# Keys' load issued behind o_t, mask rows placed by GpSimd, first step's parts split earlier, values evacuated by ScalarE

## The chip, the core and the metric

The kernel runs on one core of a Trainium2 chip. The metric is the device time of one execution in microseconds, lower is better. Every time of the kernel before is from three timed runs or from one profiled execution.

## What is computed

Sixteen batches of 256 tokens with 256 features go through four layers, each added to its own input, and each conditioned on a vector of 128 numbers per batch. Cut to what matters:

```python
# layer 0: attention with q = k = v, 16 heads of width 16, float32
kx = modulated_linear(x, s, k_aff_w, k_aff_b, k_w, k_b).reshape(B, N, H, D)
scores = jnp.einsum('bnhd,bnjd->bnhj', kx, kx) / math.sqrt(D)   # heads of ONE token against each other
A = jax.nn.softmax(scores, axis=-1)
out = jnp.einsum('bnhj,bnjd->bnhd', A, kx).reshape(B, N, F)
x = x + modulated_linear(out, s, o_aff_w, o_aff_b, o_w, o_b)
# layer 1: modulated linear, clip to +-256; layer 2: 256 -> 64 -> 256 with relu and per-batch weights
# layer 3: weights decoded from the condition vector, W_dec is (128, 257*30)
```

So for each token a 16x16 matrix of scores is made, softmaxed and applied to the token's 16 head vectors.

## The kernel before, in words

The work is cut into 8 steps of two batches (512 tokens). Everything is written out by hand: each engine has one list of instructions, and the order across engines is set by semaphores alone. A step `s` does attention ("B"), while the layers behind it ("C") run for the step before, and the projection and splitting of keys ("K", "P") and the transposes of x ("X") run for the steps after. Scores are four units `n` of 16 token groups each per step; units 0 and 1 of a step are computed at the end of the step before.

- **TensorE** makes scores (L1019), values (L1035), keys' projection (L997), layer 0's output projection (L1065), layer 1 (L1075), layer 2 and 3 (L1085 to L1116) and transposes (L987).
- **VectorE** subtracts the row maximum (L758, L761), sums rows (L768, L771), transposes 32x32 blocks (L778), copies values out of PSUM into `o_rows` (`o_evacuate`, L790), and splits keys. The keys are float32, the score matmuls bfloat16: `split_high` (L739) casts to `part_h`, GpSimd makes the residue (L490), `split_middle` (L744) and `split_low` (L749) give `part_m` and `part_l`. It also keeps `x_res` (`keep_x`, L730) and modulates the key weights (`prepare_a`, L723).
- **ScalarE** does the exponent (L600), copies the transposed weights onto a block diagonal `diag` (L611, four pieces a unit), evacuates keys (L594), layer 1 (L619), x_t (L577) and out_sb (L667).
- **GpSimd** normalises by the row sums (L483), makes the residue, modulates weights (L496), and in step 0 zeroes `diag` (L555) and scales the decoder's output (L540 to L549), on which `inner_matrices` (L1045, L1047) and, behind it in TensorE's list, the first L1065 wait.
- **SyncE** issues nearly all DMAs, in the order of its list. `spread` (L373) puts each part of the keys into `gram` (12 DMAs of 264 KB a step), stores the keys to DRAM (L356) and loads them back as `keys_v` (L386). `o_t` (L406) is loaded from `o_rows` by four DMAs once all four units of values are evacuated; `load_gates` (L336, L340) and the store of the output (L414) follow.

Two rows of `gram` hold a mask that makes scores of other tokens hugely negative. Both buffers of `gram` get theirs by four small DMAs each (`mask_rows`, L346). The second buffer of `gram` serves as the place for W_dec until `decoder` (L1006) has read it, and `diag`'s memory holds the raw weights until then.

For the set-up, TensorE's list is: transposes of x, of affine and raw weights, `decoder(1)` (L1006, needs VectorE's copy of the first half out of PSUM, L911), style products, `square_sums`, `project_keys` for step 1 (L997), then the scores of step 0.

Of the kernel before, what the change touches and what calls it, by code (L numbers as in the profile page):

```python
# [29 lines left out]
P = 128  # L30
# [28 lines left out]
def cond_resid_kernel(nc, x, cond, ka_w, ka_b, k_w, k_b, oa_w, oa_b, o_w, o_b, w1, b1, la_w, la_b,  # L59
# [30 lines left out]
    with ExitStack() as ctx:  # L90
# [108 lines left out]
        mask_done = sem("mask_done")  # L199
        ld_mask = [sem(f"ld_mask{p}") for p in range(2)]  # L200
# [80 lines left out]

        def steps(eng, body):
# [14 lines left out]
        def _(sp):  # L297
# [52 lines left out]
            def spread(a):  # L350

                evacuated, read, split, stored = 4 * (a.i + 1), CH * (a.i - 1), a.i + 1, 64 * (a.uses + 1)
# [12 lines left out]
                if a.i == 1:  # L365
                    sp.wait_ge(su_u, UCH)
                    mask_rows(1)
# [10 lines left out]
                if start:  # L378
                    for q in range(4):
                        store_keys(q)  # L380

                    sp.wait_ge(su_rows_ev, 3)
                    sp.dma_start(rows_dram, row_sb[0:B, :]).then_inc(st_rows, 16)
                sp.wait_ge(st_keys[a.par], stored)
# [10 lines left out]
            def body(s, stages):  # L395
# [6 lines left out]
                if "B" in stages:  # L402

                    sp.wait_ge(o_ev, CH * (s.i + 1))
                    for t in range(CH):
                        sp.dma_start(o_t[:, :, t].rearrange("p k x g -> p k (x g)"),  # L406
                                     o_rows[32 * t:32 * t + D].rearrange("p h x g -> p h (x g)")).then_inc(ld_o, 16)
                    load_gates(s)
# [23 lines left out]
            sp.wait_ge(mask_done, 2)  # L432
            mask_rows(0)
            sp.wait_ge(part_pads, 3)
            spread(Step(0, 0, 0))
            decoder_out()
# [6 lines left out]
        def _(pool):  # L443
# [109 lines left out]
            residue(Step(0, 0, 0))  # L553
            pool.wait_ge(su_dem, 2)
# [5 lines left out]
        def _(act):  # L560
# [60 lines left out]

            def body(s, stages):
# [21 lines left out]
                if "B" in stages and not ends:  # L644
                    exponent(s, 3)
# [13 lines left out]
                if "B" in stages and not ends:  # L659
                    spread_diagonal(s, 3)  # L660
                if "X" in stages:
                    x_evacuate(following(following(s)))
                if "C" in stages:
# [27 lines left out]
        def _(dve):  # L691
# [89 lines left out]
            def o_evacuate(s, n):  # L781
                k = CH * s.i + n
                dve.wait_ge(av_mm, k + 1)
                if n == 0:
                    wait(dve, ld_o, 64 * s.i)
                    if s.i == 0:
                        dve.wait_ge(st_u, 16 * 5)
                src = psum[:, OB + n % 2, :].rearrange("p (r q h) -> p r q h", r=4, q=4)
                dst = o_rows[:, :, :, n * 4:n * 4 + 4].rearrange("p h (t q) r -> p r q (h t)", t=2)
                dve.tensor_copy(dst, src).then_inc(o_ev, 1)  # L790
# [29 lines left out]
            def body(s, stages):  # L820
# [39 lines left out]
                if "B" in stages and not ends:  # L860
# [3 lines left out]
                    o_evacuate(s, 0)  # L864
                    transpose(s, 3)
                if "B" in stages and not ends:
                    o_evacuate(s, 1)
# [383 lines left out]
```

## Time and profile before

| | us |
|---|---|
| median of 3 runs | 335.21 (329.67 to 338.76) |
| profiled execution, its own time | 327.81 |
| its span, first to last instruction | 326.1 |
| TensorE busy | 248.2 (76%) |
| VectorE busy | 209.5 (64%) |
| ScalarE busy | 160.3 (49%) |
| GpSimd busy | 128.7 (39%) |

Busy shares are averages over a set-up of about 45 us, eight steps, and a tail. No engine is busy all the time, so what ends each wait has to be read stage by stage. Times in rows are microseconds from the span's start.

### The profile page before, as it was taken

The numbers are of one execution on the slowest core, as the hardware profiler recorded it, in microseconds if no ns is written. First come the engines' busy times: TensorE is split into PE (matmuls) and PEld (weight loads), VectorE is DVE, ScalarE is ACT, GpSimd is POOL, SyncE is SP. The second block draws the span as 40 slices with busy tenths as digits, with TensorE's granted clock in tenths as the row PEclk, the third lists the DMA queues.
The fourth block names the chain that finished last, engine by engine and source line by source line (L and its number), as shares of the span: only waits on it lengthen the run. The fifth ranks groups of instructions, "written<-read, shape, count | busy, mean of one in ns | idle before, by whom it ended". The sixth has DMA issues, their size and how long they took to land.

```text
span 326.1 us, 9377 instructions
## 1 busy us (share of the span) xinstructions
PE 248.2 (76%) x3981; PEld 190.8 (59%) x3981; DVE 209.5 (64%) x356; ACT 160.3 (49%) x278; POOL 128.7 (39%) x136
## 2 busy tenths in 40 slices
PE   2859964547489887987989798889799786865773
PEld 1715853326258676766867685767578575633552
DVE  0207366964049986997897799779869972951220
ACT  1513307540336747484755657485748543671021
POOL 8420315240871518152742545171529423440300
PEclk9876895755989999999999999999999995989798
DMA  6985987797698438996997899699979956004301
GB/s 171 390 222 147 221 188 197 166 249 155 119 243 205 146 50 245 224 252 109 284 228 181 195 252 236 129 259 226 235 132 238 251 118 156 4 0 60 119 0 64
DMA packets 62360, 57.60 MB, mean 177 GB/s; under 512 B 27008, under 2 KB 47536, under 8 KB 62190
## 3 DMA queue, kind: packets, MB, share of 16 engines
q1 hardware_dynamic: 62062, 56.78, 73.5%
q8 instruction: 31, 0.51, 0.7%
q0 software_dynamic: 256, 0.22, 0.2%
q14 instruction: 11, 0.09, 0.1%
HBM read 17.79 MB, written 8.92 MB: 82 GB/s over the span
## 4 chain that ended last, share of the span: by engine, by line
PE 35%; SPq 16%; DVE 13%; DMA 13%; issue 10%; ACT 7%; POOL 4%; ACTq 0%; POOLq 0%; DVEq 0%
DMA o_t<-o_rows 10%; PE psum L1065 10%; SPq L299 7%; PE psum L1075 6%; PE psum L1035 6%; ACT diag L611 6%; SPq L406 5%; PE psum L1019 3%; DVE o_rows L790 3%; PE psum L1116 3%; DMA gram<-part_l 3%; SPq L373 3%; PE psum L1085 2%; DVE z L761 2%; DVE row_max L758 2%
## 5 line engine op out<-in xcount | busy, mean ns | idle before, releaser
L611 ACT ACTIVATE diag<-z_t 32x512 f32<-32x512 f32 x128 | 80.2, 626 | 25.5 <-DVE z_t L778 23.0
L483 POOL TENSOR_TENSOR z<-z,row_inv 128x512 f32<-128x512 f32 x32 | 34.3, 1074 | 117.8 <-DVE row_inv L771 117.8
L600 ACT ACTIVATE z<-z 128x512 f32<-128x512 f32 x32 | 20.2, 631 | 73.7 <-DVE z L761 73.7
L1035 PE MATMUL psum<-diag,keys_v 128*16 128x128 f32 x1024 | 36.8, 293 | 18.8 <-ACT diag L611 18.6
L1019 PE MATMUL psum<-gram 98*32 98x32 bf16 x2048 | 38.4, 246 | 14.2 <-DMA gram<-part_l 6.4
L1019 PEld LDWEIGHTS psum<-gram 98*32 98x32 bf16 x2048 | 35.2, 158 | 20.8 <-issue 12.6
L1065 PE MATMUL psum<-o_t,w_mod 128*128 128x256 f32 x128 | 33.2, 418 | 16.7 <-DMA o_t<-o_rows 15.5
L1035 PEld LDWEIGHTS psum<-diag,keys_v 128*16 128x16 f32 x1024 | 28.1, 112 | 27.7 <-ACT diag L611 18.7
L1065 PEld LDWEIGHTS psum<-o_t,w_mod 128*128 128x128 f32 x128 | 26.1, 209 | 23.9 <-DMA o_t<-o_rows 18.1
L790 DVE COPY o_rows<-psum 128x512 f32<-128x512 f32 x32 | 33.5, 1048 | 7.1 <-PE psum L1035 6.6
L997 PE MATMUL psum<-x_t,w_mod 128*128 128x256 f32 x128 | 34.9, 433 | 0.4 <-DVE w_mod L897 0.4
L496 POOL TENSOR_TENSOR w_mod<-w_t,table_c 128x1024 f32<-128x1024 f32 x16 | 30.0, 1898 | 4.9 <-DVE x L807 4.9
L1075 PE MATMUL psum<-x,w_mod 128*128 128x256 f32 x128 | 29.8, 386 | 1.0 <-DVE x L798 1.0
L997 PEld LDWEIGHTS psum<-x_t,w_mod 128*128 128x128 f32 x128 | 27.4, 219 | 5.3 <-issue 0.4
L798 DVE SCALAR_TENSOR_TENSOR x<-psum,table_c,x_res 128x256 f32<-128x256 f32 x32 | 14.0, 479 | 25.6 <-PE psum L1065 24.7
L778 DVE STREAM_TRANSPOSE z_t<-z 128x512 f32<-128x512 f32 x32 | 22.5, 703 | 10.9 <-POOL z L483 10.9
L758 DVE TENSOR_REDUCE row_max<-psum 128x16 f32<-128x512 f32 x32 | 21.4, 669 | 12.6 <-PE psum L1019 12.6
L1075 PEld LDWEIGHTS psum<-x,w_mod 128*128 128x128 f32 x128 | 23.7, 190 | 4.9 <-DVE x L798 1.4
L768 DVE TENSOR_REDUCE row_sum<-z 128x16 f32<-128x512 f32 x32 | 21.7, 679 | 5.9 <-ACT z L600 4.9
L619 ACT ACTIVATE y<-psum,bias,table_c 128x256 f32<-128x256 f32 x32 | 16.3, 558 | 15.0 <-PE psum L1075 14.9
L761 DVE TENSOR_TENSOR z<-psum,row_max 128x512 f32<-128x512 f32 x32 | 22.1, 692 | 1.1
L490 POOL TENSOR_TENSOR rest<-keys,part_h 128x1024 f32<-128x1024 f32 x8 | 17.1, 2134 | 11.3 <-DVE part_h L739 11.3
(115 smaller groups left out, 326.7 us busy)
## 6 DMA issues: line engine op xcount, KB each, us to landing
gram<-part_h SPq DMA_DIRECT2D x48, 264.0 KB, 5.7
gram<-part_m SPq DMA_DIRECT2D x32, 264.0 KB, 7.3
gram<-part_l SPq DMA_DIRECT2D x16, 264.0 KB, 8.0
x_in<-in_x_dram SPq DMA_DIRECT2D x8, 512.0 KB, 5.3
keys_dram<-keys SPq DMA_DIRECT2D x32, 128.0 KB, 5.8
keys_v<-keys_dram SPq DMA_DIRECT2D x8, 512.0 KB, 3.5
o_t<-o_rows SPq DMA_DIRECT2D x32, 128.0 KB, 4.2
out_dram<-out_sb SPq DMA_DIRECT2D x8, 512.0 KB, 4.5
```

The lines of the kernel that those rows point to most:

```text
L299: sp.dma_start(dst, src).then_inc(s, 16)
L483: pool.tensor_tensor(z[:, b], z[:, b], row_inv[:, b, :].unsqueeze(2).to_broadcast([P, GC, 32]), ALU.mult).then_inc(norm_done, 1)
L496: pool.tensor_tensor(w_mod[n][:, :, :, :], w_t[:, n].unsqueeze(1).to_broadcast([P, NB, KC, F]), styles.unsqueeze(3).to_broadcast([P, NB, K ...
L611: act.activation(diag[r, b, :, r], z_t[r, b], ACT.Copy).then_inc(diag_done, 1)
L758: dve.tensor_reduce(row_max[:, b, :], scores, AX_X, ALU.max).then_inc(max_done, 1)
L761: dve.tensor_tensor(z[:, b], scores, row_max[:, b, :].unsqueeze(2).to_broadcast([P, GC, 32]), ALU.subtract).then_inc(z_done, 1)
L790: dve.tensor_copy(dst, src).then_inc(o_ev, 1)
L997: last = mm(pa[:, o, N * b:N * (b + 1)], w_mod[0][:, b, c, o * P:(o + 1) * P], x_t[:, c, N * b:N * (b + 1)], start=(c == 0), stop=(c == KC ...
L1019: last = mm(psum[32 * q:32 * q + 32, SC + n % 2, 32 * g:32 * g + 32], left[:, :, q * G + grp], right[:, :, q * G + grp], start=True, stop= ...
L1035: last = mm(psum[32 * c:32 * c + D, OB + n % 2, P * r:P * (r + 1)], keys_v[:, s.par, :, c * GC + n * 4 + r], diag[:, n % 2, c * 4 + r, :], ...
L1065: last = mm(rest_banks(c)[:, o, N * b:N * (b + 1)], w_mod[1][:, b, k, o * P:(o + 1) * P], src, start=(k == 0), stop=(k == KC - 1))
L1075: last = mm(rest_banks(c)[:, o, N * b:N * (b + 1)], w_mod[2][:, b, k, o * P:(o + 1) * P], x1[:, k, N * b:N * (b + 1)], start=(k == 0), sto ...
```

## The change

Four edits, independent of each other in the code:

1. `spread` no longer ends with the load of `keys_v`; a new `load_values` does it, and in a step it is issued behind the four `o_t` DMAs and ahead of the gates.
2. The mask rows of the first `gram` buffer are copied by GpSimd (two copies onto two partitions, 8192 bfloat16 each) behind its first residue, not by SyncE's DMAs; those of the second buffer are issued by SyncE right behind the first `spread`, not inside the second. GpSimd's zeroing of `diag` now waits for the two copies.
3. VectorE's `split_middle` and `split_low` of step 0 stand right behind `split_high`, ahead of the permuting copies of the output weights.
4. In all steps but the last, the four evacuations of values (128x512 float32 from PSUM, written with a step of 64 elements) are made by ScalarE: units 0 and 1 behind layer 1, unit 2 behind the fourth piece of the diagonal, unit 3 behind x_t.

```diff
@@ SyncE: spread, load_values, a step's body
-                if a.i == 1:
-                    sp.wait_ge(su_u, UCH)
-                    mask_rows(1)
...
                     sp.dma_start(rows_dram, row_sb[0:B, :]).then_inc(st_rows, 16)
+                    sp.wait_ge(mask_done, 2)
+                    sp.wait_ge(su_u, UCH)
+                    mask_rows(1)
+            def load_values(a):
+
+                read, stored = CH * (a.i - 1), 64 * (a.uses + 1)
                 sp.wait_ge(st_keys[a.par], stored)
                 wait(sp, av_mm, read)
                 sp.dma_start(keys_v[:, a.par, :, :], keys_dram[a.par].rearrange("q j t d g -> (q j t) d g"))\
...
+                if "P" in stages:
+                    load_values(following(s))
+                if "B" in stages:
                     load_gates(s)
...
-            sp.wait_ge(mask_done, 2)
-            mask_rows(0)
             sp.wait_ge(part_pads, 3)
             spread(Step(0, 0, 0))
+            load_values(Step(0, 0, 0))
@@ GpSimd
             residue(Step(0, 0, 0))
+            pool.wait_ge(r1_done, 1)
+            for side in range(2):
+                wait(pool, mask_placed, side)
+                rows = mask[96:98, side, :].rearrange("p (t n) -> p t n", t=NB)
+                pool.tensor_copy(gram[96:98, 0, side, :, :, 0:N], rows.unsqueeze(1).to_broadcast([2, H, NB, N]))\
+                    .then_inc(mask_placed, 1)
+            pool.wait_ge(mask_placed, 2)
             pool.wait_ge(su_dem, 2)
             pool.memset(diag[:, :, :, :], 0.0).then_inc(diag_zero, 1)
@@ ScalarE
+            def o_evacuate(s, n):
+
+                k = CH * s.i + n
+                act.wait_ge(av_mm, k + 1)
+                if n == 0:
+                    wait(act, ld_o, 64 * s.i)
+                    if s.i == 0:
+                        act.wait_ge(st_u, 16 * 5)
+                act.activation(o_rows_of(n), values_of(n), ACT.Copy).then_inc(o_ev, 1)
...
                 if "B" in stages and not ends:
+                    o_evacuate(s, 0)
+                    o_evacuate(s, 1)
                     exponent(s, 3)
...
                     spread_diagonal(s, 3)
+                    o_evacuate(s, 2)
                 if "X" in stages:
                     x_evacuate(following(following(s)))
+                if "B" in stages and not ends:
+                    o_evacuate(s, 3)
@@ VectorE
             split_high(first)
+            split_middle(first)
+            split_low(first)
             dve.wait_ge(ld_w, 16 * 4)
@@ TensorE, scores
-                    pe.wait_ge(ld_mask[0], 16 * 2 * NB)
+                    pe.wait_ge(mask_placed, 2)
```

How it moves instructions is shown at three places. First SyncE's queue from the second `spread` (for step 1) into the rest of step 0. In the names, `um_pad` and `ybias` are the decoder's results being loaded back. Before:

```order
L356 DMA keys_dram<-keys 16x32x64 x2
L346 DMA gram<-mask 2x16x256 x4
L373 DMA gram<-part_h 16x8x1056 x6
L373 DMA gram<-part_m 16x8x1056 x4
L356 DMA keys_dram<-keys 16x32x64 x2
L373 DMA gram<-part_l 16x8x1056 x2
L386 DMA keys_v<-keys_dram 128x1024
L326 DMA um_pad<-u_dram 128x16x30 x2
L329 DMA ybias<-u_dram 30x8x1 x2
L406 DMA o_t<-o_rows 128x2x128 x4
```

And now:

```order
L365 DMA keys_dram<-keys 16x32x64 x2
L379 DMA gram<-part_h 16x8x1056 x6
L379 DMA gram<-part_m 16x8x1056 x4
L365 DMA keys_dram<-keys 16x32x64 x2
L379 DMA gram<-part_l 16x8x1056 x2
L335 DMA um_pad<-u_dram 128x16x30 x2
L338 DMA ybias<-u_dram 30x8x1 x2
L418 DMA o_t<-o_rows 128x2x128 x4
L398 DMA keys_v<-keys_dram 128x1024
```

The mask left the stretch, and the load of `keys_v`, with its wait for the stores of the keys, went from ahead of the decoder's loads to behind `o_t`.

Second, VectorE in the set-up, from `split_high` on. Before:

```order
L739 CAST part_h<-keys 128x4x256
L906 COPY y<-diag 128x256 x2
L730 TENSOR_SCALAR x_res<-x_t,biases 128x512 x2
L911 COPY o_rows<-psum 128x1024
L913 COPY z<-psum 128x256
L915 TENSOR_SCALAR z<-psum 128x256
L744 CAST part_m<-rest 128x4x256
L749 TENSOR_TENSOR part_l<-rest,part_m 128x4x256
L723 TENSOR_SCALAR w_mod<-w_t,table_a 128x256 x4
```

And now, followed by GpSimd's list around the new copies at the same time of the program:

```order
L775 CAST part_h<-keys 128x4x256
L780 CAST part_m<-rest 128x4x256
L785 TENSOR_TENSOR part_l<-rest,part_m 128x4x256
L935 COPY y<-diag 128x256 x2
L766 TENSOR_SCALAR x_res<-x_t,biases 128x512 x2
L940 COPY o_rows<-psum 128x1024
L942 COPY z<-psum 128x256
L944 TENSOR_SCALAR z<-psum 128x256
L759 TENSOR_SCALAR w_mod<-w_t,table_a 128x256 x4
```

```order
L491 DMA b_dec_t<-in_L_cond_b_dec_dram 128x30 x2
L504 TENSOR_TENSOR rest<-keys,part_h 128x1024
L572 COPY gram<-mask 2x32x256 x2
L576 MEMSET diag 128x4096
L497 TENSOR_TENSOR z<-z,row_inv 128x512 x2
```

The two splits moved ahead of the copies `y<-diag`, `x_res` and `o_rows<-psum`, and GpSimd has two copies of 8192 elements between its residue and its memset.

Third, ScalarE in a step from layer 1's evacuation to the next step's exponent. Before:

```order
L619 ACTIVATE y<-psum,bias,table_c 128x256 x4
L600 ACTIVATE z<-z 128x512
L651 ACTIVATE act<-psum 128x256
L611 ACTIVATE diag<-z_t 32x16x32 x4
L657 ACTIVATE y<-psum,table_c 128x256
L611 ACTIVATE diag<-z_t 32x16x32 x4
L577 ACTIVATE x_t<-psum 128x1024
L667 ACTIVATE out_sb<-psum 128x512 x2
```

And now:

```order
L640 ACTIVATE y<-psum,bias,table_c 128x256 x4
L651 ACTIVATE o_rows<-psum 128x4x4x32 x2
L621 ACTIVATE z<-z 128x512
L684 ACTIVATE act<-psum 128x256
L632 ACTIVATE diag<-z_t 32x16x32 x4
L690 ACTIVATE y<-psum,table_c 128x256
L632 ACTIVATE diag<-z_t 32x16x32 x4
L651 ACTIVATE o_rows<-psum 128x4x4x32
L598 ACTIVATE x_t<-psum 128x1024
L651 ACTIVATE o_rows<-psum 128x4x4x32
L703 ACTIVATE out_sb<-psum 128x512 x2
```

Four copies joined ScalarE's list: two ahead of the exponent of unit 3, one on either side of x_t.

## Rows read from the trace of the kernel before

**Rows 1.** Chain that ended last, steps 3 to 4: start, us, engine or DMA, line.

```profile
173.97 1.06 PE psum L1035 x32
175.05 1.09 DVE o_rows L790
176.16 0.61 SPq L406
178.56 4.85 DMA o_t<-o_rows
183.46 3.73 PE psum L1065 x16
```

**Rows 2.** Timeline of ScalarE, step 3: start, us, operation, count, [idle before, releaser].

```profile
166.81 0.63 ACT L600 ACTIVATE z<-z 128x512 f32<-128x512 f32 x1 [3.29 <-DVE z L761]
...
170.72 2.57 ACT L611 ACTIVATE diag<-z_t 32x512 f32<-32x512 f32 x4
174.09 1.03 ACT L577 ACTIVATE x_t<-psum 128x1024 f32<-128x1024 f32 x1 [0.80 <-DVE x_res L730]
```

**Rows 3.** Timeline of GpSimd, set-up, step 1 and step 3.

```profile
6.03 1.20 POOL L466 TENSOR_SCALAR_AFFINE_SELECT mask<-mask 2x512 bf16<-2x512 bf16 x2
...
19.88 2.12 POOL L490 TENSOR_TENSOR rest<-keys,part_h 128x1024 f32<-128x1024 f32 x1 [8.20 <-DVE part_h L739]
38.30 3.51 POOL L555 MEMSET diag<- 128x4096 f32 x1 [16.30 <-PE psum L978]
...
82.09 0.21 POOL L540 TENSOR_TENSOR table_c<-ybias,b_dec_c 128x8 f32<-128x8 f32 x1 [13.15 <-DMA ybias<-u_dram]
...
157.11 0.88 POOL L507 TENSOR_TENSOR w_down<-down_sb,down_row 128x128 f32<-128x128 f32 x2
...
169.54 3.75 POOL L496 TENSOR_TENSOR w_mod<-w_t,table_c 128x1024 f32<-128x1024 f32 x2
```

**Rows 4.** Timeline of VectorE, set-up and step 3.

```profile
26.13 1.22 DVE L911 COPY o_rows<-psum 128x1024 f32<-128x1024 f32 x1
...
34.10 0.18 DVE L920 COPY table_c<-style 128x32 f32<-128x32 f32 x1
...
39.40 2.45 DVE L923 TENSOR_SCALAR table_c<-style 128x32 f32<-128x32 f32 x1
...
172.41 1.56 DVE L730 TENSOR_SCALAR x_res<-x_t,biases 128x512 f32<-128x512 f32 x2
```

**Rows 5.** Timeline of TensorE, set-up to step 1.

```profile
30.70 1.97 PE L1006 MATMUL psum<-gram,cond_t 128*32 128x512 f32 x16
...
38.07 5.18 PE L997 MATMUL psum<-x_t,w_mod 128*128 128x256 f32 x16
45.81 2.31 PE L1019 MATMUL psum<-gram 98*32 98x32 bf16 x128 [2.56 <-DMA gram<-part_l]
...
75.77 2.28 PE L1019 MATMUL psum<-gram 98*32 98x32 bf16 x128 [5.21 <-issue]
...
88.11 2.85 PE L1045 MATMUL psum<-x,gcols 128*128 128x480 f32 x4 [4.41 <-POOL x L549]
```

**Rows 6.** SyncE's DMA queue, first and second spread.

```profile
25.10 2.84 SPq L346 DMA_DIRECT2D gram<-mask  x4
...
57.70 5.26 SPq L373 DMA_DIRECT2D gram<-part_h  x6
...
67.51 1.30 SPq L373 DMA_DIRECT2D gram<-part_l  x2
74.16 0.35 SPq L386 DMA_DIRECT2D keys_v<-keys_dram  x1
```

**Rows 7.** Windows of 2 us: length, busy of PE, PEld, DVE, ACT, POOL, then granted clock, DMA share, GB/s.

```profile
24.00:26.00 2.00, 1.45 (x8) 0.00 (x0) 1.34 (x4) 0.00 (x0) 0.00 (x0) 0.50 0.86 253
...
32.00:34.00 2.00, 2.00 (x15) 1.11 (x10) 1.04 (x5) 0.01 (x1) 0.00 (x0) 1.00 1.07 239
...
64.00:66.00 2.00, 0.28 (x8) 0.23 (x12) 1.72 (x4) 1.62 (x3) 1.81 (x2) 0.75 1.07 204
```

**Rows 8.** Page, DMA issues: count, KB each, median us from issue to landing.

```profile
keys_v<-keys_dram SPq DMA_DIRECT2D x8, 512.0 KB, 3.5
```

More of the change, by code:

```diff
@@ L199, in cond_resid_kernel @@
         mask_done = sem("mask_done")
+        mask_placed = sem("mask_placed")
         ld_mask = [sem(f"ld_mask{p}") for p in range(2)]
@@ L280, in by_batch, with values_of, o_rows_of @@
             return m[:, :, :].rearrange("p k (t n) -> p k t n", t=NB)
+        def values_of(n):
+            return psum[:, OB + n % 2, :].rearrange("p (r q h) -> p r q h", r=4, q=4)
+        def o_rows_of(n):
+            return o_rows[:, :, :, n * 4:n * 4 + 4].rearrange("p h (t q) r -> p r q (h t)", t=2)
         def steps(eng, body):
@@ L350, in spread @@
             def spread(a):
-                evacuated, read, split, stored = 4 * (a.i + 1), CH * (a.i - 1), a.i + 1, 64 * (a.uses + 1)
+                evacuated, read, split = 4 * (a.i + 1), CH * (a.i - 1), a.i + 1
                 sp.wait_ge(keys_ev, evacuated)
@@ L784, in o_evacuate @@
                 if n == 0:
[L785 to L790, printed above, removed]
+                    dve.wait_ge(o_ev, k)
+                    dve.wait_ge(ld_o, 64 * s.i)
+                dve.tensor_copy(o_rows_of(n), values_of(n)).then_inc(o_ev, 1)
             def add_l0(c, o):
@@ L863, in body @@
                     row_sums(s, 3)
-                    o_evacuate(s, 0)
                     transpose(s, 3)
-                if "B" in stages and not ends:
-                    o_evacuate(s, 1)
-                    o_evacuate(s, 2)
                 if ends:
@@ L875, in body @@
                     prepare_a(following(a))
-                if "B" in stages and not ends:
-                    o_evacuate(s, 3)
                 if "S" in stages:
@@ L915, in _ @@
             dve.tensor_scalar(aff_t[:, 2, :], psum[:, 1, 0:F], GAIN, None, ALU.mult).then_inc(su_aff, 1)
-            split_middle(first)
-            split_low(first)
             prepare_a(following(first))
```

## The prediction, on record before the changed kernel was run

> **What bounds the kernel now.** I read the chain that ended last first. In a steady step it runs round a loop: the last unit's value matmuls end, VectorE evacuates them (175.05, 1.09 us), SyncE issues the four `o_t` loads from 176.16 on, the last of them lands 4.85 us after its issue, and TensorE starts L1065 at 183.46 [rows 1]. So the evacuation of unit 3 is the one VectorE copy of the four that stands on the path. Then the timelines by engine. Steady steps are about 29.6 us long; step 1 is about ten longer and the first score matmul starts only at 45.81, so the set-up is where time lies. There the scores of step 0 wait 2.56 us for the last part of `gram`, though TensorE was done with L997 at 43.25 (38.07 + 5.18) [rows 5]. SyncE's queue shows why: its parts stand behind four mask DMAs of 2.84 us together, and the parts of step 1 start at 57.70 [rows 6]. In step 1 TensorE waits 4.41 us for GpSimd's `u_scaled` (88.11) [rows 5], and GpSimd had been idle 13.15 us until the decoder's result landed at 82.09 [rows 3], because SyncE stood at the load of `keys_v` until 74.16 before it could issue the decoder's loads [rows 6].
>
> **Mask rows of step 0, and parts split earlier.** On SyncE this takes 2.84 us off the path [rows 6]: `gram`'s last part would land at about 43, and the scores could start at TensorE's own 43.3, a gain of 2.5 (45.81 - 43.3) [rows 5]. But the work went to GpSimd: two copies of 8192 elements a partition. No row has such a copy. The nearest single-input rows are the memset of 4096 elements in 3.51 us, 0.86 ns each, and the two selects of 512 in 1.20 us, 1.17 ns each with their fixed cost; the two-input residue took 2.12 us for 1024, 2.07 ns [rows 3]. So a copy is between 7.0 and 17.0 us; I take 0.9 ns, 7.4 us, since it has one input. The Trainium skill, GPSIMD Engine Reference, Performance versus the Vector engine, puts a one-input body at 1.03 cycles an element, by which a copy would be an estimated 7.0 us.
>
> They start at 22.0, right behind the residue (19.88 + 2.12) [rows 3], and what I weigh most is what VectorE does meanwhile. While GpSimd's memset ran, 38.30 to 41.81 [rows 3], a VectorE operation on a 128x32 tile that started at 39.40 took 2.45 us and ended at 41.85, where its like took 0.18; and `keep_x` at 172.41 took 1.56 us for two copies, ending 0.7 after GpSimd's w_mod ended at 173.29 [rows 3, 4]. So some VectorE operations between SBUF tiles wait for a GpSimd instruction to end. The Trainium skill, SBUF, Who interferes with whom, says the same as a rule (copies, casts and scalar operations between SBUF tiles, and operations with two SBUF inputs, are shut out for the whole of the other's instruction, and the first to issue wins); by it a copy onto two partitions locks out as much as one onto 128, which no row here shows.
>
> Order of events then: `split_middle` wakes at 22.0 with GpSimd and runs 0.7 us; copy 1 from 22.7 to 30.1; `split_low` 1.2 us, 30.1 to 31.3; copy 2 to 38.7; `keep_x` 0.9; then L911, 1.22 us, ends at 40.8. Before it ended at 27.35 [rows 4], and TensorE came to `decoder(1)` at 30.70 [rows 5]. So `decoder(1)`, style products, square sums and L997 move by 10.1 (40.8 - 30.7), and L997 ends at 53.4 instead of 43.25. TensorE has idled more by then, and it came back from idling at the lower clock (0.50 in 24 to 26, 1.00 in 32 to 34) [rows 7]; L997 took 5.18 where as many matmuls take 3.73 at the full clock [rows 1, 5], and I add 1.5 for that (bounds 0 and 5). Scores start at 54.9: 9.1 later than before, not 2.5 earlier.
>
> **How much of that reaches the end.** Step 0 itself keeps its length, 25 us. The parts for step 1 were late before because SyncE's queue was: they started at 57.70 [rows 6]. Now VectorE's last copies of the decoder's output move with the square sums by 11.6, so `decoder_out` is issued from about 56, and behind it, x_in and two stores, the parts start at 63.2 (+5.5). From there the DMA engines are full (share 1.07) [rows 7], and the last part lands at 81.2 instead of 75.7. Then edit 1 pays: SyncE ends the parts at 74.3, and has no wait of 5.35 us (68.81 to 74.16) for `keys_v` [rows 6], so the decoder's loads go out at 74.3, about as before. In the DMA engines they stand behind parts landing at 81.2, but no longer behind the 512 KB of `keys_v`. Before, the result came 6.4 us after the last part (82.09 against 75.7); without the load's share of its 3.5 us [rows 8], about 2.4, it comes 4.0 after, at 85.2: 3.1 later. `u_scaled`, inner matrices and the first L1065 follow one to one, and `o_t`, issued by 84, lands in time. So of 9.1 us some 6 are given back, and **the set-up and step 1 cost +3.1**; with copies of 7.0 and no cost of clock it is +0.8, and each further microsecond of a copy adds two.
>
> **The second buffer's mask rows**, moved to SyncE behind the first spread, cost 2.84 us there while SyncE would wait for `decoder_out`'s copies anyway: nothing. If those copies come earlier, it is on the queue, but it also leaves the second spread.
>
> **Values on ScalarE, steps 0 to 6.** VectorE loses four copies of about 1.05. That is no gain: the transpose of unit 3 waits for GpSimd anyway, and `keep_x`, now first behind it at 170.3, meets GpSimd's w_mod (169.54 to 173.29) [rows 3] and ends no sooner than about 174. Unit 0 and 1 fall into ScalarE's idle 3.29 us ahead of the exponent at 166.81 [rows 2]: the values end at about 164.6 and 165.4, so two copies fit if each takes up to 1.1. Unit 2 follows the diagonal at 173.29, then x_t (1.03, needs `keep_x`), then unit 3 at 175.05 at the earliest. What one takes on ScalarE no row shows: the exponent over 512 columns takes 0.63 [rows 2], but VectorE's copy took 1.09 with this scattered writing [rows 1] and 1.22 for 1024 contiguous columns [rows 4], so writing costs it nearly double. Between 0.6 and 1.05 I take 0.9, nearer the row with the same pattern. Then: unit 2 to 174.2, x_t to 175.2, unit 3 to 176.1, where VectorE ended at 176.14. So **0 per step**; with 0.6 it is -0.3, with 1.05 and its queueing +0.3. The out_sb copies and the next exponent behind it have 1.5 us or more of room.
>
> **keys_v behind o_t, steady steps.** Its issue takes 0.35 [rows 6]; the gates and parts move back by that. `o_t` itself comes no sooner: SyncE had `keys_v` out 1.7 us before it had to issue `o_t`. GpSimd's L507 at 157.11 follows its residue without waiting for the gates [rows 3]; gates later by up to 1 us would shift its five small operations into VectorE's splits and adds, which are on the path to the diagonal. I put 0, bounds 0 and +0.5 a step.
>
> **Sum.** 326.1 + 3.1 + 0 = 329.2 for the span, 330.9 for the profiled execution (which had 1.7 around its span): 1.009 times 327.81. On the median of 335.21 shown, that is 338.
>
> **Rivals.**
> (a) *GpSimd's copies don't hold VectorE up*, because they touch two partitions, or VectorE's operations slip in. For it: the stall rows are of 128-partition operations. Against: the stall looks like one for whole instructions. Then scores start at 43.3 (-2.5); the second spread starts at 53.0 (2.84 less ahead of it, and 1.83 less waiting), its last part lands at 71.0, the decoder's result at 75.0, and TensorE's 88.11 becomes 81.0. That is -7.1: span 319.0, 328 on the median, 2.2% faster.
> (b) *The copies are slow*, like a two-input operation: at 1.5 ns an element a copy takes 12.3, two add 9.8 more: span 339.0, 348; at 2.07 ns some 358. Decides from about 9 us a copy, where the change is 2% slower. For it: broadcast and many short rows; against: both one-input rows.
> (c) *Steady steps lose*: ScalarE's scattered copy takes 1.05 or more, so that the exponent of unit 3 and then the diagonal come late, or the gates collide with VectorE's splits: +0.8 in six steps, span 334.0, 343.
> (d) *Step 0 and 1 take nothing of the delay* because no queue was really late: +9.1, 344. I count it with (b).
>
> **How the numbers follow.** Forecast 0.50, (a) 0.20, (b) with (d) 0.12, (c) 0.18. The forecast's own range is 334 to 341. The range for 8 in 10 reaches to (a) at the low end and beyond (c) into the short end of (b): 326 to 346. Under 2% a measurement of this kernel can hardly tell a change (its three runs lie 2.7% apart). Faster by over 2% is most of (a) and little else, 0.17; slower by over 2% is (b), (d), more than half of (c) and the forecast's tail, 0.28; within 2%, 0.55.
>
> **What would show it.** Right: two GpSimd copies of 7 to 8 us from 22 on; `split_low` or `keep_x` of VectorE lasting several microseconds and ending with a copy; `decoder(1)` near 41 and scores of step 0 near 54; but the decoder's result on GpSimd only about 3 us later than 82.09. ScalarE's o_rows copies of 0.9, `o_t` issued as before. Wrong: VectorE working through 22 to 31 with its usual durations, scores near 43; copies of over 9 us; or the exponent of unit 3 behind a copy instead of VectorE.

## The result, and the profile after

| | median, us | kernel before on the same chip, us | ratio, 95% interval |
|---|---|---|---|
| changed kernel | 337.28 (331.16 to 344.83, 20 runs) | 334.60 (20 runs) | 1.015 (1.009 to 1.021) |
| the same kernel, a second time | 337.37 (333.72 to 341.67, 12 runs) | 334.30 (17 runs) | 1.019 (1.011 to 1.027) |

The change makes the kernel slower, by 0.8 to 0.9% in the medians and by 1.5 to 1.9% in the ratios. A ratio, here and in the table of the experiments, leaves out runs counted as disturbed, those over 1.5% above the fastest of their kernel, so it can hang on few runs (two of experiment 10; of the kernel before beside experiments 5 to 8, one of 17 is counted undisturbed). By the means of all runs the loss is 0.6 and 0.9%. So the size is known only as 0.6 to 1.9%. The forecast was 338, 0.9% slower. The profiled execution of the changed kernel took 338.41 us with a span of 336.6, against 327.81 and 326.1 before; about half of that distance will turn out to lie in two steps at TensorE's lower clock.

First GpSimd's and VectorE's timelines of the changed kernel in the set-up (start, duration, engine, line, operation, and in brackets the idle time ahead and what ended it). They answer to [rows 3, 4].

```profile
20.43 2.12 POOL L504 TENSOR_TENSOR rest<-keys,part_h 128x1024 f32<-128x1024 f32 x1 [8.84 <-DVE part_h L775]
22.62 15.48 POOL L572 COPY gram<-mask 2x8192 bf16<-2x8192 bf16 x2
49.90 3.52 POOL L576 MEMSET diag<- 128x4096 f32 x1 [11.80 <-PE psum L1005]
```

```profile
22.59 0.69 DVE L780 CAST part_m<-rest 128x1024 bf16<-128x1024 f32 x1 [2.31 <-POOL rest L504]
23.31 7.92 DVE L785 TENSOR_TENSOR part_l<-rest,part_m 128x1024 bf16<-128x1024 f32 x1
31.15 7.46 DVE L935 COPY y<-diag 128x256 f32<-128x256 f32 x2
38.53 0.87 DVE L766 TENSOR_SCALAR x_res<-x_t,biases 128x512 f32<-128x512 f32 x2
39.33 1.21 DVE L940 COPY o_rows<-psum 128x1024 f32<-128x1024 f32 x1
```

The two copies take 7.53 and 7.89 us, the second from 30.21 on. VectorE's third split, elsewhere 1.22 us, ends 1.1 us after the first copy does. The first of its next two copies takes 7.18 us and ends with GpSimd's second copy; the two took 0.65 us together in experiment 10. What TensorE does meanwhile, to be read beside [rows 5]:

```profile
38.67 1.12 PE L988 MATMUL psum<-ident,y 128*128 128x128 f32 x4 [11.62 <-DVE y L935]
40.59 3.63 PE L1033 MATMUL psum<-gram,cond_t 128*32 128x512 f32 x16
49.63 3.70 PE L1024 MATMUL psum<-x_t,w_mod 128*128 128x256 f32 x16
53.26 2.26 PE L1046 MATMUL psum<-gram 98*32 98x32 bf16 x128
98.32 3.69 PE L1092 MATMUL psum<-o_t,w_mod 128*128 128x256 f32 x16 [1.21 <-DVE um_pad L849]
```

The scores of step 0 start at 53.26 instead of 45.81, 7.45 later, but the first output projection (L1092, L1065 in the kernel before) at 98.32 instead of 94.50, only 3.8 later. SyncE's queue shows what step 1 gives back; it answers to [rows 6], and the last row is GpSimd's add that waits for the decoder's result [rows 3].

```profile
62.67 4.53 SPq L379 DMA_DIRECT2D gram<-part_h  x6
67.24 2.92 SPq L379 DMA_DIRECT2D gram<-part_m  x4
70.21 1.46 SPq L365 DMA_DIRECT2D keys_dram<-keys  x2
71.71 1.36 SPq L379 DMA_DIRECT2D gram<-part_l  x2
73.11 7.81 SPq L335 DMA_DIRECT2D um_pad<-u_dram  x2
80.97 1.82 SPq L338 DMA_DIRECT2D ybias<-u_dram  x2
82.83 3.95 SPq L418 DMA_DIRECT2D o_t<-o_rows  x4
87.23 0.79 SPq L398 DMA_DIRECT2D keys_v<-keys_dram  x1
```

```profile
85.93 0.21 POOL L554 TENSOR_TENSOR table_c<-ybias,b_dec_c 128x8 f32<-128x8 f32 x1 [7.87 <-DMA ybias<-u_dram]
```

The wait ahead of `keys_v` is gone, and `um_pad` is issued right behind the last part. But its two issues now take 7.81 us where they took 2.84 [rows 6]: a wait for stored keys has become a slow issue while the DMA engines are still full (DMA share 1.10, 229 GB/s from 73 to 81).

A steady step, ScalarE's timeline of the changed kernel, to be read beside [rows 1, 2]:

```profile
138.81 2.00 ACT L651 ACTIVATE o_rows<-psum 128x512 f32<-128x512 f32 x2 [1.08 <-PE psum L1062]
145.08 2.57 ACT L632 ACTIVATE diag<-z_t 32x512 f32<-32x512 f32 x4
147.68 1.09 ACT L651 ACTIVATE o_rows<-psum 128x512 f32<-128x512 f32 x1
148.55 1.07 ACT L598 ACTIVATE x_t<-psum 128x1024 f32<-128x1024 f32 x1
149.51 1.19 ACT L651 ACTIVATE o_rows<-psum 128x512 f32<-128x512 f32 x1
```

The group of all 28 such copies has a mean of 1113 ns, against 1048 for VectorE's 32 in the kernel before; the forecast had 0.9 us. Unit 3's copy starts only when x_t is done and ends at 150.70. Its values had been ready at 149.34 (TensorE's last values of the step, 148.26 and 1.08 us), so a VectorE copy of 1.05 would have ended about 150.4. VectorE, without the four copies, is held instead in `keep_x`, which took 1.56 us in step 3 before [rows 4], behind GpSimd's w_mod:

```profile
144.75 3.51 DVE L766 TENSOR_SCALAR x_res<-x_t,biases 128x512 f32<-128x512 f32 x2
```

### The profile page after: what moved, and what is told of

Same layout as the page of the kernel before. It is cut to its first block, busy times and chain, and to the rows that moved or that the text cites. A ratio compares the mean times of both kernels' runs of the same rounds, so it can differ in the third digit from the quotient of the medians.

```text
span 336.6 us, 9377 instructions
## 1 busy us (share of the span) xinstructions
PE 249.5 (74%) x3981; PEld 191.9 (57%) x3981; DVE 210.2 (62%) x328; ACT 187.3 (56%) x306; POOL 144.9 (43%) x138
## 4 chain that ended last, share of the span: by engine, by line
PE 35%; DVE 15%; ACT 15%; issue 13%; DMA 11%; SPq 6%; POOL 4%; ACTq 0%; DVEq 0%; POOLq 0%
PE psum L1092 10%; DMA o_t<-o_rows 10%; ACT diag L632 8%; SPq L418 5%; PE psum L1102 5%; ACT o_rows L651 3%; PE psum L1062 3%; DVE y L935 2%; PE psum L1046 2%; DVE z L797 2%; DVE row_max L794 2%; PE psum L1112 2%; PE psum L1024 2%; DVE x L840 2%; PE psum L1014 1%
## 5 line engine op out<-in xcount | busy, mean ns | idle before, releaser
L1092 PE MATMUL psum<-o_t,w_mod 128*128 128x256 f32 x128 | 36.4, 448 | 21.4 <-DMA o_t<-o_rows 20.2
L1092 PEld LDWEIGHTS psum<-o_t,w_mod 128*128 128x128 f32 x128 | 28.4, 227 | 29.6 <-DMA o_t<-o_rows 22.8
L651 ACT ACTIVATE o_rows<-psum 128x512 f32<-128x512 f32 x28 | 29.7, 1113 | 7.5 <-PE psum L1062 7.3
L510 POOL TENSOR_TENSOR w_mod<-w_t,table_c 128x1024 f32<-128x1024 f32 x16 | 31.3, 1976 | 4.9 <-DVE x L840 4.9
L1024 PE MATMUL psum<-x_t,w_mod 128*128 128x256 f32 x128 | 33.1, 416 | 0.0
L1024 PEld LDWEIGHTS psum<-x_t,w_mod 128*128 128x128 f32 x128 | 26.1, 210 | 4.2
L766 DVE TENSOR_SCALAR x_res<-x_t,biases 128x512 f32<-128x512 f32 x16 | 25.4, 1629 | 0.0
L640 ACT ACTIVATE y<-psum,bias,table_c 128x256 f32<-128x256 f32 x32 | 16.2, 557 | 14.8 <-PE psum L1102 14.8
```

The costliest lines, as they stand in the source:

```text
L510: pool.tensor_tensor(w_mod[n][:, :, :, :], w_t[:, n].unsqueeze(1).to_broadcast([P, NB, KC, F]), styles.unsqueeze(3).to_broadcast([P, NB, K ...
L651: act.activation(o_rows_of(n), values_of(n), ACT.Copy).then_inc(o_ev, 1)
L766: dve.tensor_scalar(x_res[:, a.par, c, :], x_t[:, c, :], biases[:, 4, c:c + 1], 2.0, ALU.add, ALU.mult)\
L1024: last = mm(pa[:, o, N * b:N * (b + 1)], w_mod[0][:, b, c, o * P:(o + 1) * P], x_t[:, c, N * b:N * (b + 1)], start=(c == 0), stop=(c == KC ...
L1092: last = mm(rest_banks(c)[:, o, N * b:N * (b + 1)], w_mod[1][:, b, k, o * P:(o + 1) * P], src, start=(k == 0), stop=(k == KC - 1))
```

## The experiments

Starts of the first output projection are from one profiled execution each; two executions of one kernel differ by 0.9 (98.32 and 99.20), and two of one set-up by 1.6 (94.50 before, 92.93 in experiment 5). The interval is that of the ratio.

| | what | first output projection | median / before on the same chip | ratio, interval |
|---|---|---|---|---|
| | before | 94.50 | | 1 |
| | changed | 98.32, 99.20 | 337.28 / 334.60 | 1.015 (1.009 to 1.021) |
| 1 | changed, mask rows by SyncE | 91.71 | 331.78 / 335.65 | 0.988 (0.976 to 1.001) |
| 2 | changed, mask copies in 16 pieces | 89.10 | 326.12 / 335.65 | 0.978 (0.968 to 0.988) |
| 3 | changed, values by VectorE | 97.90 | 335.73 / 335.65 | 1.001 (0.994 to 1.008) |
| 4 | changed, keys_v ahead of o_t | 98.94 | 340.54 / 335.65 | 1.019 (1.006 to 1.031) |
| 5 | before, values by ScalarE | 92.93 | 336.95 / 336.61 | none |
| 6 | as 2, values by VectorE | 88.12 | 328.06 / 336.61 | 0.970 (0.963 to 0.976) |
| 7 | mask rows by GpSimd's queue, values by VectorE | 88.72 | 328.73 / 336.61 | 0.978 (0.971 to 0.986) |
| 8 | changed, memsets in place of copies | 94.09 | 334.32, one run / 336.61 | none |
| 9 | changed again | 99.20 | 337.37 / 334.30 | 1.019 (1.011 to 1.027) |
| 10 | before, edits 1 and 3 | 89.88 | 329.40 / 334.30 | 0.976 (0.966 to 0.985) |
| 11 | as 7, values by ScalarE | 89.40 | 327.38 / 334.30 | 0.980 (0.974 to 0.986) |
| 12 | as 6, keys_v ahead of o_t | 89.49 | 329.90 / 334.30 | 0.987 (0.982 to 0.993) |

### 1. Mask rows of step 0 by SyncE again

```diff
+            sp.wait_ge(mask_done, 2)
+            mask_rows(0)
             sp.wait_ge(part_pads, 3)
             spread(Step(0, 0, 0))
...
-                pool.tensor_copy(gram[96:98, 0, side, :, :, 0:N], rows.unsqueeze(1).to_broadcast([2, H, NB, N]))\
-                    .then_inc(mask_placed, 1)
```

> The changed kernel, with the mask rows of step 0 placed by four loads of SyncE ahead of the first spread, as before; GpSimd copies nothing, all else stays changed. Theory (the two GpSimd copies shut VectorE out and so delay decoder(1)): VectorE's third split takes about 1.2 us instead of 7.92, TensorE's 11.6 us of idle time at the second weight transposes is gone, the first scores start at about 45 to 46, the first L1092 at about 94 or earlier; some 3 to 5 us faster than the changed kernel, 0.99 to 1.00 of the kernel before. Rival (VectorE's long operations come from their own new place behind the first split): the long operations and scores near 53 stay, time within 1 us of the changed kernel.

The third split takes 1.23 us, `decoder(1)` starts at 30.77 and the scores at 45.83. Against the changed kernel the first output projection comes 6.6 us earlier, more than the 3 to 5 expected, and the median relative to before falls from 1.008 to 0.988. The long VectorE operations belong to GpSimd's copies, not to the splits' new place.

### 2. The same copies in sixteen pieces

```diff
-            for side in range(2):
-                wait(pool, mask_placed, side)
+            for k in range(16):
+                side, h = k // 8, 2 * (k % 8)
+                wait(pool, mask_placed, k)
...
-                pool.tensor_copy(gram[96:98, 0, side, :, :, 0:N], rows.unsqueeze(1).to_broadcast([2, H, NB, N]))\
+                pool.tensor_copy(gram[96:98, 0, side, h:h + 2, :, 0:N], rows.unsqueeze(1).to_broadcast([2, 2, NB, N]))\
                     .then_inc(mask_placed, 1)
```

> The changed kernel, with each of GpSimd's two mask copies cut into eight of 1024 elements a partition; the same bytes by the same engine. If a VectorE operation waits for the end of one GpSimd instruction: no VectorE operation between 22 and 40 us takes over about 2 us, decoder(1) comes back to about 31, the first scores wait for GpSimd's last piece at about 39 to 43, the first L1092 at 90 to 94; 4 to 8 us faster than the changed kernel. Rival (VectorE is held by the traffic as such, whatever its portions): the sum of VectorE's delays stays near 15 us, scores near 53, time as the changed kernel.

VectorE's and GpSimd's timelines of this kernel:

```profile
23.95 1.94 DVE L786 TENSOR_TENSOR part_l<-rest,part_m 128x1024 bf16<-128x1024 f32 x1
25.82 2.36 DVE L936 COPY y<-diag 128x256 f32<-128x256 f32 x2
28.10 2.45 DVE L767 TENSOR_SCALAR x_res<-x_t,biases 128x512 f32<-128x512 f32 x2
30.47 1.20 DVE L941 COPY o_rows<-psum 128x1024 f32<-128x1024 f32 x1
```

```profile
23.26 19.26 POOL L573 COPY gram<-mask 2x1024 bf16<-2x1024 bf16 x16
42.58 3.53 POOL L577 MEMSET diag<- 128x4096 f32 x1
```

GpSimd needs 19.26 us for what took 15.48, yet each VectorE operation waits for the end of one piece at most: the copies and `keep_x` take 1.22 to 1.27 us each while the pieces take 1.07 to 1.12, `decoder(1)` starts at 31.73, and the scores at 44.16. What VectorE lost was not the bytes but whole instructions. By engine time this is the dearest way to place the mask, and it is one of the fastest kernels: 2.2% under the kernel before, 2.8% in medians. Against the changed kernel that is more than the 4 to 8 us expected.

### 3. Values by VectorE again

```diff
                     row_sums(s, 3)
+                    o_evacuate(s, 0)
                     transpose(s, 3)
+                if "B" in stages and not ends:
+                    o_evacuate(s, 1)
+                    o_evacuate(s, 2)
```

(and unit 3 behind `prepare_a`, as before; ScalarE's four calls are gone)

> The changed kernel, with the values of steps 0 to 6 evacuated by VectorE at its old places. Theory (a ScalarE copy takes 1.1 us, and the unit 3 copy leaves 0.25 to 0.3 us later than VectorE's would): 1.5 to 2 us faster than the changed kernel, 1.009 of the kernel before. Rival (the step period is set elsewhere, and the two slow steps of the changed kernel are what it lost): within 0.5 us of the changed kernel. Second rival (with four copies fewer VectorE had gained elsewhere): 1 to 3 us slower.

The median relative to before falls from 1.008 to 1.000, and its interval (0.994 to 1.008) lies below both of the changed kernel's (from 1.009 and 1.011). The set-up is that of the changed kernel (scores at 53.12, first output projection at 97.90), so what there is comes from the steps or from chance. That set-up alone would be 3.4 us, 1.0% over the kernel before, and the interval of 3 ends below it: this one time does not fit the account, and no run shows why.

### 4. keys_v ahead of o_t again

```diff
                 if "P" in stages:
                     spread(following(s))
+                    load_values(following(s))
...
-                if "P" in stages:
-                    load_values(following(s))
```

> The changed kernel, with the load of keys_v back at the end of each spread, ahead of o_t. Theory (edit 1 helps only step 1, by taking SyncE's wait for the stored keys and 512 KB out of the way of the decoder's loads): the decoder's result reaches GpSimd's table_c 2 to 8 us later than 85.93, the first L1092 1 to 6 us later, steady steps unchanged; 1 to 5 us slower than the changed kernel. Rival (keys_v behind o_t costs each steady step 0.2 to 0.5 us by its late gates, and gives nothing in step 1): 1 to 3 us faster.

SyncE's queue and GpSimd's add in this kernel:

```profile
71.72 1.30 SPq L379 DMA_DIRECT2D gram<-part_l  x2
78.98 0.35 SPq L398 DMA_DIRECT2D keys_v<-keys_dram  x1
79.37 2.98 SPq L335 DMA_DIRECT2D um_pad<-u_dram  x2
82.41 2.68 SPq L338 DMA_DIRECT2D ybias<-u_dram  x2
85.13 3.71 SPq L419 DMA_DIRECT2D o_t<-o_rows  x4
```

```profile
86.76 0.21 POOL L553 TENSOR_TENSOR table_c<-ybias,b_dec_c 128x8 f32<-128x8 f32 x1 [8.69 <-DMA ybias<-u_dram]
```

The parts are issued at the same time as in the changed kernel (71.72 against 71.71). With `keys_v` ahead, SyncE waits until 78.98 and issues `um_pad` 6.3 us later, and still the result comes only 0.83 us later: the issues that took 7.81 now take 2.98. By this pair edit 1 is worth 0.8 us there, not 2.4: the DMA share is 1.00 from 73 to 79 here and 1.10 in the changed kernel, so an early `um_pad` joins transfers that already fill the engines. One pair is little where two executions of one kernel differ by 0.9. Over all fourteen profiles the result comes 13.3 to 14.6 us after the issue of the last part in the ten with edit 1 (mean 13.9), and 14.1 to 15.0 in the four without (mean 14.6); from the issue of the first part the means are 22.9 and 24.2. So edit 1 gives 0.7 to 1.3 us.

### 5. Values by ScalarE in the kernel before

```diff
+            def o_evacuate(s, n):
...
+                act.activation(o_rows_of(n), values_of(n), ACT.Copy).then_inc(o_ev, 1)
```

(edit 4 as in the change, nothing else)

> The kernel before with one edit alone: ScalarE evacuates the values of steps 0 to 6. Theory (a copy takes 1.1 us on ScalarE, the last copy of a step leaves about 0.3 us later): 1.004 to 1.008 of the kernel before, set-up unchanged, first L1065-like matmul of project_o at 94 to 95, each undisturbed step 0.2 to 0.4 us longer. Rival (the 1.4 per cent that the changed kernel lost to its variant with VectorE come from more steps at TensorE's lower clock, because TensorE idles longer in each): 1.010 or more, with more of the project_o groups at 5.4 us. Second rival (nothing): 1.000 to 1.003.

336.95 against 336.61, 0.1% apart, 12 and 17 runs, without an interval. A loss of 1% from this edit alone is not seen; one of 0.3% could not be.

### 6 and 7. Both repairs

6 joins the edits of 2 and 3. In 7 the loads of the mask rows are issued by GpSimd:

```diff
+            pool.wait_ge(mask_done, 2)
+            for side in range(2):
+                for t in range(NB):
+                    pool.dma_start(gram[96:98, 0, side, :, t, 0:N],
+                                   mask[96:98, side, N * t:N * (t + 1)].unsqueeze(1).to_broadcast([2, H, N]))\
+                        .then_inc(ld_mask[0], 16)
```

> The changed kernel with both repairs: the mask copies in sixteen pieces, and VectorE evacuating the values. Theory (the two losses add): set-up as in the kernel with pieces (first project_o at about 89), steady steps 0.3 us shorter: 0.965 to 0.975 of the kernel before. Rival (the pieces' gain already holds the steady one): 0.978 as with pieces alone.

> The changed kernel, VectorE evacuating the values, and the mask rows of step 0 loaded by four transfers that GpSimd's queue issues as soon as the mask is made (about 8 us), not by SyncE and not copied. Theory: no VectorE operation between 20 and 40 us is held up, the last part of gram lands at about 43, scores of step 0 start at TensorE's own 40 to 44, first project_o at 87 to 90: 0.960 to 0.975 of the kernel before. Rival (the short packets delay the input loads behind which they stand): the first matmuls come 1 to 3 us later, and so does all else: 0.975 to 0.985.

Both do it: scores at 43.53 and 43.00, the first output projection at 88.12 and 88.72, 3.0 and 2.2% under the kernel before, 2.5 and 2.3% in medians. 7 lies outside its expected 0.960 to 0.975, in the range of its rival. In 7 the four issues took 2.62 us of GpSimd's time from 7.53 on; the second x_in transposes started at 26.66, and at 27.40 in experiment 11, the other kernel with these loads. In the twelve kernels or executions without them they started between 24.23 and 26.47. So the two latest of fourteen are these two, which speaks for a delay of the input loads (1.5 us between the means), though `decoder(1)`, at 28.99 and 29.73, is not later than in 10 (29.63). The rows of 7 show no held VectorE operation between 20 and 36 us. In 6 GpSimd's memset of `diag` catches a small VectorE copy on the way to the decoder's stores:

```profile
41.90 3.62 DVE L945 COPY table_c<-style 128x32 f32<-128x32 f32 x1
```

### 8. Memsets in place of the copies

```diff
-                pool.tensor_copy(gram[96:98, 0, side, :, :, 0:N], rows.unsqueeze(1).to_broadcast([2, H, NB, N]))\
-                    .then_inc(mask_placed, 1)
+                pool.memset(gram[96:98, 0, side, :, :, 0:N], 0.0).then_inc(mask_placed, 1)
```

> The changed kernel, with GpSimd's two mask copies replaced by memsets of the same two-partition tiles to zero: the mask's values are left out, and GpSimd reads nothing. If VectorE's two-input operation waits only for a GpSimd instruction that reads: split_low takes 1.2 us at 23.3 and ends at about 24.5, and the single-input copy to y still waits for a memset's end. If VectorE waits for any GpSimd instruction: split_low again lasts until the first memset ends. Memsets of 8192 elements at 0.43 to 0.86 ns each: 3.5 to 7 us. One look, no timing.

```profile
21.99 14.33 POOL L571 MEMSET gram<- 2x8192 bf16 x2
```

```profile
21.96 7.50 DVE L778 CAST part_m<-rest 128x1024 bf16<-128x1024 f32 x1 [2.31 <-POOL rest L504]
29.50 1.23 DVE L783 TENSOR_TENSOR part_l<-rest,part_m 128x1024 bf16<-128x1024 f32 x1
30.64 6.11 DVE L933 COPY y<-diag 128x256 f32<-128x256 f32 x2
```

This time the memset began as the second split did, and that cast was held for 7.50 us. The third split, with two inputs, then ran at its usual 1.23 us in the middle of the second memset (29.2 to 36.3), and the single-input copy behind it was held until that memset's end. So the operation with two SBUF inputs waited for a GpSimd instruction that reads, as the copies of the change do, and not for one that only writes; single-input copies waited for both. The Trainium skill, SBUF — State Buffer, Who interferes with whom, states that a VectorE instruction with two SBUF inputs contends with a GpSimd instruction that reads SBUF and not with one that only writes it. The trace agrees: 7.92 us against the copies, 1.23 against the memsets.

### 9. The changed kernel a second time

> The changed kernel itself, on the chip of the next three. Theory: 1.005 to 1.015 of the kernel before. Its trace, taken a second time, tells what belongs to the kernel and what to the single execution: VectorE's two long operations of 7.9 and 7.5 us, the first project_o near 98.3 and ScalarE's copies of 1.1 us should come again; the number of steps in which the project_o matmuls take 5.4 us instead of 3.7 may differ.

Copies of 15.48 us together, VectorE operations of 7.92 and 7.47, ScalarE's copies of 1098 ns, the first output projection at 99.20: these belong to the kernel. The output projections of 5.3 us or more again number four of eight, but two of them are now 6.72 and 5.95.

### 10 to 12. Parts of the change

10 is the kernel of 1 with VectorE evacuating, that is, edits 1 and 3 alone (with them the second buffer's mask rows move). 11 is 7 with ScalarE evacuating. 12 is 6 with `keys_v` ahead, by the diff of 4.

> The kernel before with edits 1 and 3 alone: keys_v behind o_t, the splits of step 0 early, and the second buffer's mask rows behind the first spread; the mask rows of step 0 by SyncE's loads, values by VectorE. Theory (these two are the part of the change that gains, in the set-up): the decoder's result at about 79, first project_o at 91 to 92, 2 to 3 us under the kernel before: 0.985 to 0.995. Rival (the first project_o comes early but keys_v behind o_t costs each steady step 0.3 or more): 0.995 to 1.005.

> The changed kernel with the mask rows of step 0 loaded from GpSimd's queue; values stay with ScalarE. It differs from the seventh kernel only in who evacuates. Theory (ScalarE's last copy leaves 0.3 us later in six steps): about 2 us slower than the seventh, 0.980 to 0.987 of the kernel before. Rival (where VectorE has the splits, the engine makes no difference to the end): 0.975 to 0.980.

> The kernel of pieces with values on VectorE, and keys_v back ahead of o_t: of the change, only the mask rows by GpSimd (in pieces) and the early splits are left. It differs from the sixth kernel only in edit 1. Theory (in step 1 edit 1 gives 0.8 us, as the decoder's result came 0.8 us later without it, since the DMA engines are full in either case; in steady steps nothing): 0.5 to 1.5 us slower than the sixth, 0.970 to 0.980. Rival (late gates cost the steady steps): 1 to 3 us faster than the sixth, 0.960 to 0.967. Second rival (edit 1 is worth over 2 us in step 1): 0.98 or more.

10 gains 4.6 us by the first output projection, which starts at 89.88 where 91 to 92 was expected, and 2.4% in the ratio, which rests on two runs, but 1.5% in medians. Against 3, which differs from it only in how the mask rows of step 0 get there, it is 8.0 us ahead at that point. 11 and 7 are equal within their intervals, and so are 2 and 6 nearly; where the set-up is repaired, who evacuates can't be told from the times. 12 is slower than 6, with intervals apart, and its 0.987 lies in the range of the second rival, which had edit 1 at over 2 us. In 12 the result came 14.8 us after the issue of the last part (61.10 to 75.90), in 6 it was 13.3 (64.11 to 77.42): 1.5 us for edit 1. Yet at 75.90 kernel 12 was ahead, since its small VectorE copy (0.17 us, at 39.47) had slipped past ahead of GpSimd's memset at 40.62, and its parts went out 3.3 us earlier. By the first output projection it was 1.4 behind. TensorE's rows of 12 and of 6 say why:

```profile
81.90 3.57 PE L1064 MATMUL psum<-x,gcols 128*128 128x480 f32 x4 [4.83 <-POOL x L562]
85.26 3.02 PE L1066 MATMUL psum<-x,ones 128*128 128x480 f32 x4
```

```profile
83.42 1.88 PE L1065 MATMUL psum<-x,gcols 128*128 128x480 f32 x4 [2.41 <-POOL x L563]
85.14 1.77 PE L1067 MATMUL psum<-x,ones 128*128 128x480 f32 x4
```

The same inner matrices took 6.6 us in 12, at a granted clock of 0.52 (82 to 88), and 3.6 in 6, at 1.00 (83 to 87), after 4.83 and 2.41 us of idle time. It is so in all fourteen profiles: 2, 6 and 8, with a wait of 2.41 to 2.73 us there, have 3.65 us of inner matrices, the other eleven, with 3.03 to 4.95, have 5.1 to 6.6. So a later result may cost more than its own delay. How much of the 1 to 2% between the two kernels this is, and how much lies in the steps, stays open.

## Why the prediction was right, and where its steps failed

**GpSimd's copies: right.** 7.4 forecast, 7.53 and 7.89 measured, 0.92 and 0.96 ns an element; rival (b) is out.

**VectorE shut out: right, with another victim.** `split_low` was held to the end of copy 1 as forecast. Behind copy 2 the forecast put `keep_x`; in fact the two copies to `y` stand there, ahead of `keep_x` in VectorE's list, and TensorE's weight transposes wait for them: 11.62 us idle. The forecast also let the second GpSimd copy start only behind `split_low`, at 31.3; it started at 30.21. The left-out copies and this wait nearly cancel, which is luck: L911's like ended at 40.54, forecast 40.8, and `decoder(1)` started at 40.59, forecast 40.8. Experiments 1, 2 and 8 show the cause. Rival (a) is out: the kernel nearest to it is 7, where nothing is held and SyncE has no mask to load ahead of the first spread. It reached the first output projection at 88.72, a gain of 5.8 on 94.50, or of 4.2 on experiment 5's 92.93, where the rival had 7.1.

**The clock: a term of +1.5 that was not there.** L1024 took 3.70 us, not 6.7, and less than the 5.18 of before. The windows of the changed kernel (read as [rows 7]) have the granted clock at 0.50, the lower level of 1.2 GHz, from 40 to 44, and at 0.95, nearly all at 2.4 GHz, from 44 to 50:

```profile
40.00:44.00 4.00, 4.00 (x20) 0.83 (x18) 2.25 (x7) 2.50 (x5) 0.00 (x0) 0.50 0.13 29
44.00:50.00 6.00, 6.00 (x43) 4.72 (x41) 0.81 (x5) 1.06 (x3) 0.10 (x1) 0.95 0.02 4
```

The low stretch fell on `decoder(1)`, 3.63 us instead of 1.97. So the slow matmuls moved to another line, and their sum stayed nearly equal (+1.66 and -1.48). That is why the scores came at 53.26, not 54.9. Against experiment 5, whose set-up is that of the kernel before but whose key projection took 6.67 us, the sum is even 1.3 us shorter.

**What step 1 gives back: size nearly right, one term of it wrong.** Parts at 62.67 (forecast 63.2), their last landing by 81.47, when the scores of step 1 start (81.2), the result at 85.93 (85.2), the first output projection +3.8 and, the second time, +4.7 (+3.1). Against experiment 5's 92.93 it would be +5.4 and +6.3, so the size is less sure than its two digits. The failed term is edit 1's 2.4 us: experiment 4 measures 0.8, experiment 12 against 6 gives 1.5, all profiles together 0.7 to 1.3. SyncE was freed, but the DMA engines behind it were not.

**Values on ScalarE: mis-sized.** A copy takes 1.10 to 1.12 us in the means of the eight profiles, above even the upper bound of 1.05. That `keep_x` is held behind w_mod (3.51 us) was forecast. What the forecast wrote beside that bound was +0.3 per step, and the rows from 147.68 to 150.70 above show how it arises. Over many steps it is less sure. From the start of one output projection to the next, leaving out the first and the last interval and those over 31 us, 20 steps with VectorE have a mean of 29.93 us and 21 with ScalarE 30.08, each mean uncertain by 0.1: 0.15 a step, or 1 us in six, where the one chain would give 1.7, and hardly more than its own uncertainty. The times of 3 speak for a loss, those of 5, 7 against 11 and 2 against 6 don't resolve it.

**keys_v behind o_t in steady steps: 0, within its bounds.** The gates do come later: in the changed kernel GpSimd's `w_down` waits for them 0.36 to 2.16 us in five steps in which it waited in neither the kernel before nor experiment 4, and `keys_v` takes 6.0 us to land instead of 3.5, but taking edit 1 back did not make the kernel faster in either pair: 12 is slower than 6, and 4 has a median 0.6% above the changed kernel's, inside its interval.

**The sum.** +3.8 or 4.7 in set-up and step 1 and +1 to 1.7 in the steps make 4.8 to 6.4 us where the forecast had 3.1; that is 1.4 to 1.9% of 334.6, and the ratios are 1.015 and 1.019. But the part of the steps is hardly above its uncertainty, and by medians the loss was only 2.7 and 3.1 us, so the times can't tell this sum from the forecast's. The order of things held; the two mis-sized terms are edit 1 and the ScalarE copy, partly cancelled by the clock's 1.5 us that didn't come. That the medians meet the forecast's 0.9% so closely is in part luck.

## What to carry to other kernels

Before giving GpSimd a long instruction, list VectorE's casts and SBUF copies, and its two-input operations, in the stretch where it runs: each may be held for the whole of it, so the price is set by the instruction's length, and cutting it into pieces of 1.2 us turned a loss of 0.8% in medians into a gain of 2.8% (ratios 1.015 and 0.978). When a wait on a queue is taken away, look whether the DMA engines behind it are free: an early issue into full engines returned 0.8 of the 6.3 us that SyncE gained in one pair, 1.5 of 5.5 in the other. Price an evacuation by a row with the same access pattern; the engine mattered less than the pattern (128x512 from PSUM with the scattered writing: 1.11 us on ScalarE, 1.05 on VectorE; written in order: two in 1.09 on ScalarE, out_sb at 175.01 before, one in 0.67 on VectorE, o_rows at 42.92).

## What the runs showed of the hardware that was not expected

- **Two partitions shut out as much as 128.** Copies on partitions 96 and 97 held operations on 128 partitions for 7.9 and 7.5 us.
- **A GpSimd instruction has a small cost of its own.** One copy over 8192 elements took 7.74 us on the mean, eight over 1024 about 9.6, but part of that is waiting: the first two of the sixteen pieces lasted 1.55 and 1.92 us while VectorE's second and third splits ran. The last eight, beside little VectorE work, took 1.04 to 1.09 each and followed each other every 1.11 us: some 0.2 us more for each instruction.
- **Steps at the lower clock.** In some steps the output projection takes 5.1 to 6.7 us instead of 3.7, and the step mostly 31 to 36 us instead of 29.1 to 30.9. TensorE's timeline of the changed kernel, and the windows of two steps (busy time of each engine in each stretch, then TensorE's granted clock, the DMA share and GB/s):

```profile
188.63 3.72 PE L1092 MATMUL psum<-o_t,w_mod 128*128 128x256 f32 x16 [2.38 <-DMA o_t<-o_rows]
218.55 5.41 PE L1092 MATMUL psum<-o_t,w_mod 128*128 128x256 f32 x16 [2.28 <-DMA o_t<-o_rows]
251.57 5.41 PE L1092 MATMUL psum<-o_t,w_mod 128*128 128x256 f32 x16 [3.03 <-DMA o_t<-o_rows]
```

```profile
188.00:192.00 4.00, 3.37 (x16) 2.96 (x16) 2.07 (x4) 2.50 (x5) 2.56 (x2) 1.00 0.87 278
218.00:224.00 6.00, 5.45 (x24) 4.25 (x28) 2.33 (x5) 2.96 (x7) 4.93 (x7) 0.72 0.96 300
```

  TensorE had idled about as long ahead of the fast one (2.38 us) as of the slow one (2.28). The profiles had between two and six such steps of eight (two in the kernel before, four and four in the changed one), at different places, so one pair of profiles can't be compared by span: of the 10.5 us between the two spans, the steps at 218.55 and 251.57 hold about 5. Why a step falls on this side stays open.
- **A stall moves the lower clock to other matmuls.** After 11.62 us of idle time it fell on `decoder(1)` (3.63 us instead of 1.97) and left the key projection behind it at the full clock (3.70 instead of 5.18). A short stall went with the same: in 2 and 6 a wait of 2.40 and 2.28 us ahead of `decoder(1)` gave 3.59 and 3.48 us there, and 3.70 behind. In the seven profiles where `decoder(1)` took 1.92 to 1.97 us, the key projection took 5.06 to 6.68.
